# Decoder block in float32 on one core: two narrow score and mix matmuls with a shared left operand joined into one wide one, the parts added on VectorE; VectorE's order in a head changed

## Chip, cores and metric

The kernel runs on one core of one Trainium2 chip. The metric is device time in microseconds (us), the median of several executions; the profile is of one execution.

## What is computed

Sixteen sequences of 256 rows and 512 columns pass through three blocks, each with a residual and a layer norm over the row: causal attention with 16 heads of 128, a gated cross block against `ctx`, and a feed-forward block with ternary weights. Only the first block is touched. Cut to what matters:

```python
q = einsum('bpd,hde->bphe', x, W_Q) + b_Q      # k, v alike
scores = einsum('bqhe,bkhe->bhqk', q, k) / sqrt(128)
scores = where(causal, scores, -1e5)
attn = softmax(scores, axis=-1)
z = einsum('bkhe,bhqk->bqhe', v, attn)
x = layernorm(x + einsum('bqhe,hed->bqd', z, W_O) + b_O)
```

## The kernel before, in words

Every float32 operand of a product is split into a high part, rounded to float32r, and a low part, the rest. A product is three matmuls into the same PSUM region: high by high, high by low, low by high (`mm3`, L503 to L507; in the timeline the moving operand stands first, the stationary one second, so `psum<-k_lo,q_hi` is high q by low k). ScalarE writes the high part out of PSUM, adding the bias, and VectorE then writes the low one (`low`, L1096).

Attention runs over 4 groups of 4 heads, in each over the 16 batches (two per turn of a hardware loop, `over_groups`), in each over 4 heads: 256 heads in all. For one head TensorE issues, in `attend`:

- `scores`: query tile 0 (rows 0 to 127) against 128 keys, three matmuls of 128 columns, then query tile 1 against 256 keys, three of 256 columns, side by side in bank `ps_s`, columns 0 to 383;
- the q and k projections of the next head, 12 matmuls of 256 columns each;
- six matmuls of 512 columns: half of an output tile of the batch before (heads 0 and 1, `outputs`) or of a value tile of the next batch (heads 2 and 3, `values`);
- `transposes` (L554) of the probabilities, three tiles of 128 by 128, after a wait for `s_norm`;
- six more matmuls of 512 columns, the other half;
- `mix`, after a wait for `s_ptlo`: key tile 0, three matmuls of 256 columns, and key tile 1, three of 128 columns into columns 128 to 255 of bank `ps_z`.

VectorE's order in a head (`attend`, L1193 on): `row_max` (L1118: add the mask, scale and take the row's extreme, tile 0 then tile 1), `qk_lo` for the next head's q, `normalise` (L1124 to L1127: reciprocal of the row sum, two multiplications of `probs` in SBUF), `qk_lo` for k, `pt_split` (L1133), then `add_output` (L1145) or `v_split` (L1107), then `z_split`, which waits for ScalarE's `z_hi`. Where the weights of a group are being split, two to four `split_w` (L1092) stand between `row_max` and q's low part; in the last group row statistics stand there.

ScalarE's order: `exps` (L880, L882, with row sums), `qk_hi` for q and k (L867), `pt_split` (L889), perhaps `split_w` and `v_split` (L874), `z_split` (L896), and behind head 1 `sum_abs` (L904), which sums absolute values of a slice of the feed-forward weights that lies in `w_abs`.

GpSimd splits each batch's x (`split_x`, L401 and L403) when x has landed and the keys that still read the old one are done; that is in head 2, for the batch two ahead. In the first group it then adds the output bias to the residual (`add_bo`, L412, two instructions). The SP queue issues in each turn `load_x` (L294; in the first group also the residual, L288) and `load_abs` (L282) for two batches. `w_abs` has two buffers, so `load_abs` waits for `sum_abs` two batches back.

Of the kernel before, what the change touches and what calls it, by code (L numbers as in the profile page):

```python
# [18 lines left out]
P = 128  # L19
# [28 lines left out]
def after(events):  # L48


    return events + 1
# [67 lines left out]
def decoder_kernel(nc, t, out):  # L119
    with ExitStack() as ctx:  # L120
# [36 lines left out]
        k_hi = sb("k_hi", [P, SEQ], F32R, phase_a)  # L157
        k_lo = sb("k_lo", [P, SEQ], F32R, phase_a)
# [5 lines left out]
        pt_hi = sb("pt_hi", [P, KEYS], F32R, phase_a)  # L164
        pt_lo = sb("pt_lo", [P, KEYS], F32R, phase_a)
# [3 lines left out]
        w_abs = sb("w_abs", [P, 2, 3 * ABS_COLS], F32, phase_a)  # L169
# [83 lines left out]
        s_ctxdma = [sem(f"s_ctxdma{i}") for i in range(2)]  # L253
        s_const2, s_gdma = (sem(n) for n in "s_const2 s_gdma".split())
# [17 lines left out]
        def _(sp):  # L272
# [6 lines left out]
            def load_abs(b):  # L279
                if not b.start:  # L280
                    sp.wait_ge(s_abs, after(b.all - 1))
                sp.dma_start(w_abs[:, b.slot, :], pick(t["w_abs"].rearrange("b p n -> p b n"), b.all)  # L282
                             ).then_inc(s_absdma[b.slot], 16)
# [21 lines left out]
            def ahead(hg):  # L305
# [4 lines left out]
                load_abs(Batch(0, 0, hg + 1))  # L310
                load_x(Batch(1, 0, hg + 1), False)
                for u in range(RING, UNITS):
                    load_w(hg + 1, u)
                load_abs(Batch(1, 0, hg + 1))
# [73 lines left out]
        def _(pool):  # L388
            for group in progress, later:
# [111 lines left out]
        def _(pe):  # L501
# [37 lines left out]
            def scores(b, h):  # L539
# [3 lines left out]
                for qt in range(TPB):  # L543
                    q = [x[:, qt * P:(qt + 1) * P] for x in (q_hi, q_lo)]
                    k = [x[:, 0:(qt + 1) * P] for x in (k_hi, k_lo)]
                    mm = mm3(ps_s[:, qt * P:qt * P + (qt + 1) * P], q, k, qt == 0, qt == TPB - 1)
# [10 lines left out]
            def mix(b, h):  # L557
# [5 lines left out]
                for kt in range(TPB):  # L563
                    v = [x[:, b.slot, kt, h * DH:(h + 1) * DH] for x in (v_hi, v_lo)]
                    p = [x[:, 0:SEQ] if kt == 0 else x[:, SEQ:KEYS] for x in (pt_hi, pt_lo)]
                    mm = mm3(ps_z[:, kt * P:SEQ], v, p, kt == 0, kt == TPB - 1)
                mm.then_inc(s_z, 1)
# [281 lines left out]
        def _(act):  # L849
# [12 lines left out]
            def qk_hi(b, h, part):  # L862
# [4 lines left out]
                nc.scalar.activation((k_hi if part else q_hi)[:, :], (ps_k if part else ps_q)[:, 0:SEQ],  # L867
# [17 lines left out]
            def pt_split(b, h):  # L885
# [3 lines left out]
                nc.scalar.copy(pt_hi[:, :], ps_pt[:, 0:KEYS]).then_inc(s_pthi, 1)  # L889
# [681 lines left out]
```

## Time and profile before

| what | us |
|---|---|
| median of 3 runs | 2914.99 |
| lowest and highest | 2914.37, 2916.75 |
| span of the profiled execution | 2912.4 |
| TensorE busy in it | 2821.6 (97%) |
| VectorE, ScalarE, GpSimd busy | 1667.2, 1154.5, 404.5 |

Of the profiled execution the page has the span only, not a time of its own; the median of the runs is 2.6 us above the span. The busy time of TensorE is a sum of pipelined matmuls whose ends are modelled, so the distance from one start to the next says more than a duration does. A PEld row is a weight load. Attention ends at about 1957 us; the two other blocks take the rest.

### The profile page before, as it was taken

The numbers are of one execution on the slowest core, as the hardware profiler recorded it, in microseconds if no ns is written. First come the engines' busy times: TensorE is split into PE (matmuls) and PEld (weight loads), VectorE is DVE, ScalarE is ACT, GpSimd is POOL, SyncE is SP. The second block draws the span as 40 slices with busy tenths as digits, with TensorE's granted clock in tenths as the row PEclk, the third lists the DMA queues.
The fourth block names the chain that finished last, engine by engine and source line by source line (L and its number), as shares of the span: only waits on it lengthen the run. The fifth ranks groups of instructions, "written<-read, shape, count | busy, mean of one in ns | idle before, by whom it ended". The sixth has DMA issues, their size and how long they took to land.

```text
span 2912.4 us, 51448 instructions
## 1 busy us (share of the span) xinstructions
PE 2821.6 (97%) x17778; PEld 2472.9 (85%) x17778; DVE 1667.2 (57%) x4206; ACT 1154.5 (40%) x3038; POOL 404.5 (14%) x282
## 2 busy tenths in 40 slices
PE   7999999999999999999999999999899989999998
PEld 6888888888888888888888888878788877888886
DVE  5555555555555655555565565657677777444344
ACT  4444444444444544444454444435433322223231
POOL 2212111010010101101011010104422210000000
PEclk9999999999999999999999999999899999999999
DMA  3101111100001200000120000003200013000000
GB/s 128 49 33 49 33 33 62 42 27 18 20 25 33 70 18 21 24 18 27 33 71 19 18 27 18 20 26 101 87 29 29 14 36 84 29 15 14 14 14 29
DMA packets 45407, 106.21 MB, mean 36 GB/s; under 512 B 5169, under 2 KB 13617, under 8 KB 45105
## 3 DMA queue, kind: packets, MB, share of 16 engines
q1 hardware_dynamic: 45360, 105.62, 11.4%
q8 instruction: 26, 0.43, 0.1%
q14 instruction: 21, 0.16, 0.0%
HBM read 97.21 MB, written 8.39 MB: 36 GB/s over the span
## 4 chain that ended last, share of the span: by engine, by line
PE 67%; issue 21%; DVE 7%; ACT 4%; POOL 1%; DVEq 0%; DMA 0%; ACTq 0%; POOLq 0%
PE psum L505 21%; PE psum L507 20%; PE psum L506 20%; PE psum L554 3%; DVE probs L1127 2%; DVE q_lo L1096 1%; PE psum L615 1%; ACT q_hi L867 1%; DVE probs L1126 1%; ACT probs L882 1%; ACT z_hi L896 1%; DVE psum L1118 1%; DVE w_lo L1092 1%; PE psum L720 1%; ACT probs L880 0%
## 5 line engine op out<-in xcount | busy, mean ns | idle before, releaser
L507 PE MATMUL psum<-x_hi,w_lo 128*128 128x256 f32 x2048 | 580.1, 283 | 0.0
L505 PE MATMUL psum<-x_hi,w_hi 128*128 128x256 f32 x2048 | 579.6, 283 | 0.5 <-DVE w_lo L1092 0.5
L506 PE MATMUL psum<-x_lo,w_hi 128*128 128x256 f32 x2048 | 579.8, 283 | 0.0
L505 PEld LDWEIGHTS psum<-x_hi,w_hi 128*128 128x128 f32 x2048 | 392.6, 192 | 0.8 <-DVE w_lo L1092 0.7
L507 PEld LDWEIGHTS psum<-x_hi,w_lo 128*128 128x128 f32 x2048 | 392.8, 192 | 0.0
L506 PEld LDWEIGHTS psum<-x_lo,w_hi 128*128 128x128 f32 x2048 | 392.4, 192 | 0.0
L1096 DVE SCALAR_TENSOR_TENSOR q_lo<-psum,bias_all,q_hi 128x256 fp32r<-128x256 f32 x256 | 123.8, 484 | 307.8 <-ACT q_hi L867 307.8
L401 POOL CAST x_hi<-x_raw 128x1024 fp32r<-128x1024 f32 x63 | 67.8, 1076 | 1613.2 <-PE psum L507 1608.5
L806 PE MATMUL psum<-xt_hi,f_w 128*128 128x512 f32 x704 | 277.1, 394 | 7.9 <-DVE xt_lo L1231 6.2
L1133 DVE TENSOR_TENSOR pt_lo<-psum,pt_hi 128x384 fp32r<-128x384 f32 x256 | 142.7, 557 | 246.2 <-ACT pt_hi L889 246.2
L806 PE MATMUL psum<-xt_lo,f_w 128*128 128x512 f32 x704 | 275.6, 391 | 0.0
L889 ACT CAST pt_hi<-psum 128x384 fp32r<-128x384 f32 x256 | 122.7, 479 | 317.9 <-PE psum L554 317.9
L505 PE MATMUL psum<-w_hi,x_hi 128*128 128x512 f32 x512 | 214.0, 418 | 10.4 <-DVE w_lo L1092 8.6
L896 ACT ACTIVATE z_hi<-psum,bias_all 128x256 fp32r<-128x256 f32 x256 | 121.5, 475 | 239.9 <-PE psum L507 236.6
L505 PE MATMUL psum<-w_hi,z_hi 128*128 128x512 f32 x512 | 213.6, 417 | 1.9 <-DVE z_lo L1096 1.1
L880 ACT ACTIVATE probs<-psum,negmax 128x128 f32<-128x128 f32 x256 | 94.0, 367 | 280.6 <-DVE negmax L1118 280.6
L507 PE MATMUL psum<-w_hi,z_lo 128*128 128x512 f32 x512 | 202.8, 396 | 0.0
L507 PE MATMUL psum<-w_hi,x_lo 128*128 128x512 f32 x512 | 202.8, 396 | 0.0
L506 PE MATMUL psum<-w_lo,x_hi 128*128 128x512 f32 x512 | 202.7, 396 | 0.0
L506 PE MATMUL psum<-w_lo,z_hi 128*128 128x512 f32 x512 | 202.7, 396 | 0.0
L867 ACT ACTIVATE k_hi<-psum,bias_all 128x256 fp32r<-128x256 f32 x256 | 121.5, 475 | 147.8 <-PE psum L507 147.8
L1118 DVE CUSTOM_DVE_ANT_0 psum<-psum,mask 128x128 f32<-128x128 f32 (+1 forms) x512 | 172.0, 377 | 6.7 <-issue 6.0
(159 smaller groups left out, 6743.6 us busy)
## 6 DMA issues: line engine op xcount, KB each, us to landing
x_raw<-in_xT SPq DMA_DIRECT2D x64, 512.0 KB, 3.7
w_raw<-in_w_attn SPq DMA_DIRECT2D x64, 256.0 KB, 2.8
ctx_raw<-in_ctxT SPq DMA_DIRECT2D x32, 512.0 KB, 3.4
w_abs<-in_w_abs SPq DMA_DIRECT2D x64, 132.0 KB, 2.1
f_raw<-in_w_ffn SPq DMA_DIRECT2D x33, 256.0 KB, 3.0
acc<-in_x SPq DMA_DIRECT2D x16, 512.0 KB, 4.8
out<-y SPq DMA_DIRECT2D x32, 256.0 KB, 2.1
wgo_raw<-in_w_gate SPq DMA_DIRECT2D x1, 1024.0 KB, 4.9
```

The lines of the kernel that those rows point to most:

```text
L505: pe.matmul(out_ap, lh, rh, start=first, stop=False, skip_group_check=True)
L506: pe.matmul(out_ap, lh, rl, start=False, stop=False, skip_group_check=True)
L507: return pe.matmul(out_ap, ll, rh, start=False, stop=last, skip_group_check=True)
L554: mm = pe.transpose(ps_pt[:, i * P:(i + 1) * P], probs[:, i * P:(i + 1) * P], ident[:, :])
L806: mm = pe.matmul(bank[f % 2 * 2 + m].rearrange("p (j n) -> p j n", j=2), w, x[:, :, c, :], start=(c == 0 and i == 0), stop=(c == CH - 1 an ...
L867: nc.scalar.activation((k_hi if part else q_hi)[:, :], (ps_k if part else ps_q)[:, 0:SEQ], ACT.Identity, bias=bias_of(b, part, h)).then_in ...
L880: nc.scalar.activation(probs[:, 0:P], ps_s[:, 0:P], ACT.Exp, bias=negmax[:, 0:1], scale=-1.0, accum_out=rowsum[:, 0:1])
L889: nc.scalar.copy(pt_hi[:, :], ps_pt[:, 0:KEYS]).then_inc(s_pthi, 1)
L896: nc.scalar.activation(z_hi[:, b.slot, h, :], ps_z[:, 0:SEQ], ACT.Identity, bias=bias_of(b, 2, h)).then_inc(s_zhi, 1)
L1096: nc.vector.scalar_tensor_tensor(out=out_ap, in0=ps, scalar=bias_ap, in1=hi_ap.bitcast(F32), op0=ALU.add, op1=ALU.subtract).then_inc(done, 1)
L1118: nc.vector.tensor_tensor_reduce(s, s, mask[:, SEQ - (qt + 1) * P:SEQ], -SCALE, 3e38, ALU.add, ALU.min, negmax[:, qt:qt + 1]).then_inc(s_m ...
L1133: nc.vector.tensor_tensor(out=pt_lo[:, :], in0=ps_pt[:, 0:KEYS], in1=pt_hi[:, :].bitcast(F32), op=ALU.subtract).then_inc(s_ptlo, 1)
```

## The change

The two parts of k, and of the transposed probabilities, lie in one tile each (`k_hl`, `pt_hl`, high part first), so one moving operand can hold a high and a low block of 128 columns. Then:

- `scores`: for query tile 0 high q by (high k, low k) is one matmul of 2 x 128 columns. Its high half goes to columns 0 to 127 of `ps_s`, its low half to columns 384 to 511. Low q by high k (128 columns) and the three matmuls of tile 1 follow. Six matmuls become five.
- `mix`: for key tile 1 high v by (high p, low p) is one matmul of 256 columns into columns 128 to 383 of `ps_z`, its low half thus beside z in columns 256 to 383. Six become five.
- `row_max`: VectorE first adds the side block and the mask into `s_side` (128 columns), then handles tile 1, then tile 0 with `s_side` in the mask's place.
- ScalarE copies the side block of z to `z_side` (128 columns), VectorE adds it to z in PSUM (`z_sum`), and only then does ScalarE write `z_hi`.
- VectorE's order in a head becomes: `row_max`, the low part of the previous head's z, `normalise`, low q, `split_w` or statistics, low k, `pt_split`, `add_output` or `v_split`, `z_sum`. The last head's low z stands behind the loop.
- `w_abs` has one buffer. `load_abs` waits for `sum_abs` of the batch before; at a group's end the first `load_abs` stands behind the loads of all weights.

```diff
-            def load_abs(b):
-                if not b.start:
-                    sp.wait_ge(s_abs, after(b.all - 1))
+                if not (b.start and b.first):
+                    sp.wait_ge(s_abs, after(b.all))
...
+                main, side = ps_s[:, 0:P], ps_s[:, KEYS:KEYS + P]
+                both = ps_s[:, :].rearrange("p (g n) -> p g n", n=P)[:, 0:KEYS // P + 1:KEYS // P, :]
+                pe.matmul(both, q_hi[:, 0:P], k_hl[:, :, 0:P], start=True, stop=False, skip_group_check=True)
+                pe.matmul(main, q_lo[:, 0:P], k_hl[:, 0, 0:P], start=False, stop=False, skip_group_check=True)
+                mm = mm3(ps_s[:, P:KEYS], [x[:, P:SEQ] for x in (q_hi, q_lo)], [k_hl[:, i, :] for i in range(2)],
+                         False, True)
...
+                mm3(ps_z[:, 0:SEQ], v[0], [pt_hl[:, i, 0:SEQ] for i in range(2)], True, False)
+                pe.matmul(ps_z[:, P:KEYS].rearrange("p (i n) -> p i n", i=2), v[1][0], pt_hl[:, :, SEQ:KEYS],
+                          start=False, stop=False, skip_group_check=True)
+                pe.matmul(ps_z[:, P:SEQ], v[1][1], pt_hl[:, 0, SEQ:KEYS], start=False, stop=True,
+                          skip_group_check=True).then_inc(s_z, 1)
...
+                nc.scalar.copy(z_side[:, :], ps_z[:, SEQ:KEYS]).then_inc(s_side_z, 1)
+                act.wait_ge(s_zsum, after(n + 1))
                 act.nop(nofuse=True)
                 nc.scalar.activation(z_hi[:, b.slot, h, :], ps_z[:, 0:SEQ], ACT.Identity,
...
+                nc.vector.tensor_tensor(out=s_side[:, :], in0=ps_s[:, KEYS:KEYS + P], in1=mask[:, P:SEQ], op=ALU.add
+                                        ).then_inc(s_side_s, 1)
+                for qt in (1, 0):
...
+            def z_sum(b, h):
+                n = GH * b.all + h
+                dve.wait_ge(s_side_z, after(n + 1))
+                nc.vector.tensor_tensor(out=ps_z[:, P:SEQ], in0=ps_z[:, P:SEQ], in1=z_side[:, :], op=ALU.add
+                                        ).then_inc(s_zsum, 1)
```

The order of the instructions on three queues follows. Names: `s_...` is the semaphore waited for; ISA rows of L1118 and L1130 are the row extreme and its read-out; other ISA and REGISTER_ALU rows are waits and address arithmetic.

TensorE, mix of the first head and scores of the second, before:

```order
L505 MATMUL psum<-pt_hi,v_hi 128x256 [waits s_zlo,s_vlo,s_ptlo]
L506 MATMUL psum<-pt_lo,v_hi 128x256
L507 MATMUL psum<-pt_hi,v_lo 128x256
L505 MATMUL psum<-pt_hi,v_hi 128x128
L506 MATMUL psum<-pt_lo,v_hi 128x128
L507 MATMUL psum<-pt_hi,v_lo 128x128
L505 MATMUL psum<-k_hi,q_hi 128x128 [waits s_klo]
L506 MATMUL psum<-k_lo,q_hi 128x128
L507 MATMUL psum<-k_hi,q_lo 128x128
L505 MATMUL psum<-k_hi,q_hi 128x256
L506 MATMUL psum<-k_lo,q_hi 128x256
L507 MATMUL psum<-k_hi,q_lo 128x256
```

And now:

```order
L507 MATMUL psum<-pt_hl,v_hi 128x256 [waits s_zlo,s_vlo,s_ptlo]
L508 MATMUL psum<-pt_hl,v_hi 128x256
L509 MATMUL psum<-pt_hl,v_lo 128x256
L569 MATMUL psum<-pt_hl,v_hi 128x256
L571 MATMUL psum<-pt_hl,v_lo 128x128
L547 MATMUL psum<-k_hl,q_hi 128x2x128 [waits s_klo]
L548 MATMUL psum<-k_hl,q_lo 128x128
L507 MATMUL psum<-k_hl,q_hi 128x256
L508 MATMUL psum<-k_hl,q_hi 128x256
L509 MATMUL psum<-k_hl,q_lo 128x256
```

Twelve matmuls, six of them of 128 columns, have become ten, two of them of 128 columns.

VectorE, the third head of a batch, before:

```order
L1096 SCALAR_TENSOR_TENSOR z_lo<-psum,bias_all,z_hi 128x256
L1118 ISA psum,negmax<-psum,mask 128x128 [waits s_scores]
L1118 ISA negmax 128x1
L1118 ISA psum,negmax<-psum,mask 128x256
L1118 ISA negmax 128x1
L1101 REGISTER_ALU
L1096 ISA [waits s_qhi]
L1096 SCALAR_TENSOR_TENSOR q_lo<-psum,bias_all,q_hi 128x256
L1124 RECIPROCAL inv<-rowsum 128x2 [waits s_exp]
L1126 TENSOR_SCALAR probs<-probs,inv 128x128 [waits s_inv]
L1127 TENSOR_SCALAR probs<-probs,inv 128x256
```

And now:

```order
L1151 TENSOR_TENSOR psum<-psum,z_side 128x128 [waits s_side_z]
L1123 TENSOR_TENSOR s_side<-psum,mask 128x128 [waits s_scores]
L1130 ISA psum,negmax<-psum,mask 128x256
L1130 ISA negmax 128x1
L1130 ISA psum,negmax<-psum,s_side 128x128 [waits s_side_s]
L1130 ISA negmax 128x1
L1103 ISA [waits s_zhi]
L1103 SCALAR_TENSOR_TENSOR z_lo<-psum,bias_all,z_hi 128x256
L1136 RECIPROCAL inv<-rowsum 128x2 [waits s_exp]
L1138 TENSOR_SCALAR probs<-probs,inv 128x128 [waits s_inv]
L1139 TENSOR_SCALAR probs<-probs,inv 128x256
```

The low part of z has moved from ahead of the row extremes to behind them, the low part of q from ahead of the reciprocal to behind the last row.

SP queue, before the loop of the first group and its first half, before:

```order
L282 DMA w_abs<-in_w_abs 128x264 x2
L300 UNCONDITIONAL_BRANCH
L300 ISA
L294 ISA [waits s_x]
L294 DMA x_raw<-in_xT 128x1024
L287 ISA
L288 ISA [waits s_accin0]
L288 DMA acc<-in_x 128x1024
L282 ISA [waits s_abs]
L282 DMA w_abs<-in_w_abs 128x264
```

And now:

```order
L284 DMA w_abs<-in_w_abs 128x264
L284 DMA w_abs<-in_w_abs 128x264 [waits s_abs]
L302 UNCONDITIONAL_BRANCH
L302 ISA
L296 ISA [waits s_x]
L296 DMA x_raw<-in_xT 128x1024
L289 ISA
L290 ISA [waits s_accin0]
L290 DMA acc<-in_x 128x1024
L283 REGISTER_ALU
L284 ISA [waits s_abs]
L284 DMA w_abs<-in_w_abs 128x264
```

The rows of the loop are the same, but each wait for `s_abs` is for one batch later, and what stands behind it (the next batch's x) waits with it.

## Rows read from the trace of the kernel before

**Rows 1.** The page: busy time, chain that ended last.

```profile
PE 2821.6 (97%) x17778; PEld 2472.9 (85%) x17778; DVE 1667.2 (57%) x4206; ACT 1154.5 (40%) x3038; POOL 404.5 (14%) x282
...
PE 67%; issue 21%; DVE 7%; ACT 4%; POOL 1%; DVEq 0%; DMA 0%; ACTq 0%; POOLq 0%
```

**Rows 2.** Timeline (start us, us), TensorE, a mix and the scores after.

```profile
1108.01 0.22 PE L505 MATMUL psum<-pt_hi,v_hi 128*128 128x128 f32 x1
1108.07 0.28 PE L506 MATMUL psum<-pt_lo,v_hi 128*128 128x128 f32 x1
...
1108.29 0.28 PE L505 MATMUL psum<-k_hi,q_hi 128*128 128x128 f32 x1
...
1108.80 0.28 PE L506 MATMUL psum<-k_lo,q_hi 128*128 128x256 f32 x1
...
1109.04 0.28 PE L505 MATMUL psum<-x_hi,w_hi 128*128 128x256 f32 x1
```

**Rows 3.** Timeline, third head of a batch, from the previous mix's end.

```profile
1100.37 0.27 PE L507 MATMUL psum<-pt_hi,v_lo 128*128 128x128 f32 x1
...
1100.83 0.47 ACT L896 ACTIVATE z_hi<-psum,bias_all 128x256 fp32r<-128x256 f32 x1 [1.73 <-PE psum L507]
...
1101.44 0.48 DVE L1096 SCALAR_TENSOR_TENSOR z_lo<-psum,bias_all,z_hi 128x256 fp32r<-128x256 f32 x1 [0.52 <-ACT z_hi L896]
...
1101.85 0.28 DVE L1118 CUSTOM_DVE_ANT_0 psum<-psum,mask 128x128 f32<-128x128 f32 x1
...
1102.24 0.33 SPq L282 DMA_DIRECT2D w_abs<-in_w_abs  x1
...
1102.61 0.37 ACT L880 ACTIVATE probs<-psum,negmax 128x128 f32<-128x128 f32 x1 [0.53 <-DVE negmax L1118]
...
1103.20 0.33 SPq L294 DMA_DIRECT2D x_raw<-in_xT  x1
...
1103.32 0.20 ACT L882 ACTIVATION_READ_ACCUMULATOR probs<-psum,negmax 128x1 f32 x1
```

**Rows 4.** Timeline, the same head, up to its transposes.

```profile
1104.41 1.04 POOL L401 CAST x_hi<-x_raw 128x1024 fp32r<-128x1024 f32 x1 [26.50 <-PE psum L507]
1104.43 0.15 DVE L1124 RECIPROCAL inv<-rowsum 128x2 f32<-128x2 f32 x1
...
1104.62 0.91 DVE L1126 TENSOR_SCALAR probs<-probs,inv 128x128 f32<-128x128 f32 x1
...
1105.27 0.39 PE L507 MATMUL psum<-w_hi,x_lo 128*128 128x512 f32 x1
1105.45 0.34 DVE L1127 TENSOR_SCALAR probs<-probs,inv 128x256 f32<-128x256 f32 x1
...
1105.85 0.55 PE L554 MATMUL psum<-ident,probs 128*128 128x128 f32 x3 [0.19 <-DVE probs L1127]
```

**Rows 5.** Timeline, the third head of another batch.

```profile
226.98 1.11 POOL L401 CAST x_hi<-x_raw 128x1024 fp32r<-128x1024 f32 x1 [24.04 <-PE psum L507]
227.12 1.13 DVE L1127 TENSOR_SCALAR probs<-probs,inv 128x256 f32<-128x256 f32 x1
...
227.84 0.39 PE L507 MATMUL psum<-w_hi,x_lo 128*128 128x512 f32 x1
```

**Rows 6.** Timeline, TensorE, entry into the transposes of a first head.

```profile
242.94 0.39 PE L507 MATMUL psum<-w_hi,z_lo 128*128 128x512 f32 x1
...
243.16 0.50 PE L554 MATMUL psum<-ident,probs 128*128 128x128 f32 x3
```

**Rows 7.** Waits over the whole span (total us, times, longest us).

```profile
POOL x_hi L401 <- PE psum L507: 1608.5, 62, 28.4
```

**Rows 8.** The page, DMA issues: KB each, us to landing.

```profile
x_raw<-in_xT SPq DMA_DIRECT2D x64, 512.0 KB, 3.7
```

**Rows 9.** Groups by form, GpSimd, 100 to 1900 us.

```profile
L403 POOL TENSOR_TENSOR x_lo<-x_raw,x_hi 128x1024 fp32r<-128x1024 f32 x60 | 147.1, 2452 | 4.8
...
L412 POOL TENSOR_TENSOR acc<-acc,bo_rows 128x512 f32 x22 | 27.9, 1289 | 0.0
```

More of the change, by code:

```diff
@@ L279, in load_abs @@
             def load_abs(b):
-                if not b.start:
-                    sp.wait_ge(s_abs, after(b.all - 1))
-                sp.dma_start(w_abs[:, b.slot, :], pick(t["w_abs"].rearrange("b p n -> p b n"), b.all)
+                if not (b.start and b.first):
+                    sp.wait_ge(s_abs, after(b.all))
+                sp.dma_start(w_abs[:, 0, :], pick(t["w_abs"].rearrange("b p n -> p b n"), b.all)
                              ).then_inc(s_absdma[b.slot], 16)
@@ L313, in ahead @@
                     load_w(hg + 1, u)
+                load_abs(Batch(0, 0, hg + 1))
                 load_abs(Batch(1, 0, hg + 1))
@@ L388, in _ @@
         def _(pool):
-            for group in progress, later:
+            for group in progress + beside, later:
                 for s in group:
@@ L562, in mix @@
                 pe.wait_ge(s_zlo, after(n))
[L563 to L567, printed above, removed]
+                v = [[x[:, b.slot, kt, h * DH:(h + 1) * DH] for x in (v_hi, v_lo)] for kt in range(TPB)]
+                mm3(ps_z[:, 0:SEQ], v[0], [pt_hl[:, i, 0:SEQ] for i in range(2)], True, False)
[3 more added lines that the diff above has]
+                          skip_group_check=True).then_inc(s_z, 1)
             def outputs(b, tt, part):
@@ L866, in qk_hi @@
                 act.nop(nofuse=True)
-                nc.scalar.activation((k_hi if part else q_hi)[:, :], (ps_k if part else ps_q)[:, 0:SEQ],
+                nc.scalar.activation(k_hl[:, 0, :] if part else q_hi[:, :], (ps_k if part else ps_q)[:, 0:SEQ],
                                      ACT.Identity, bias=bias_of(b, part, h)
@@ L902, in sum_abs @@
                 for m in range(3):
-                    piece = w_abs[:, b.slot, m * ABS_COLS:(m + 1) * ABS_COLS]
+                    piece = w_abs[:, 0, m * ABS_COLS:(m + 1) * ABS_COLS]
                     mm = nc.scalar.activation(piece, piece, ACT.Abs, accum_out=pick(wsum, b.all)[:, m:m + 1])
@@ L1101, in qk_lo @@
                 dve.wait_ge(s_khi if part else s_qhi, after(n + 1))
-                low((k_lo if part else q_lo)[:, :], (ps_k if part else ps_q)[:, 0:SEQ], bias_of(b, part, h),
-                    (k_hi if part else q_hi)[:, :], s_klo if part else s_qlo)
+                low(k_hl[:, 1, :] if part else q_lo[:, :], (ps_k if part else ps_q)[:, 0:SEQ], bias_of(b, part, h),
+                    k_hl[:, 0, :] if part else q_hi[:, :], s_klo if part else s_qlo)
             def v_split(b, tt):
@@ L1194, in attend @@
                     row_max(b, h)
+                    if h:
+                        z_split(b, h - 1)
+                    elif not (b.start and b.first):
+                        z_split(b.prev(), GH - 1)
+                    normalise(b, h)
+                    more = not (b.end and h + 1 == GH)
+                    nb, nh = (b, h + 1) if h + 1 < GH else (b.next(), 0)
+                    if more:
+                        qk_lo(nb, nh, 0)
                     if isinstance(b.hg, int) and b.hg == GROUPS - 1 and not b.first:
@@ L1206, in attend @@
                             split_w(b.hg + 1, u)
-                    more = not (b.end and h + 1 == GH)
-                    nb, nh = (b, h + 1) if h + 1 < GH else (b.next(), 0)
-                    if more:
-                        qk_lo(nb, nh, 0)
-                    normalise(b, h)
                     if more:
```

30 lines of the change are left out of this document (15 added, 15 removed).

## The prediction

> **What bounds the kernel.** I read the page first. TensorE is busy 97% of the span, and it holds 67% of the chain that ended last; the 21% called issue are its own steps from one matmul to the next [rows 1]. VectorE at 57% and ScalarE at 40% have room [rows 1]. So in attention a slot taken from TensorE is time, as long as three things that TensorE waits for still come early enough in each head: the normalised probabilities (transposes), the low part of the transposed ones (mix), the low part of k (scores). Then I read the timeline of single heads.
>
> **Term 1: two slots fewer per head.** I take distances from start to start. The 128-column matmuls from 1108.07 to 1108.29 are two steps in 0.22 us, 0.11 each; the 256-column ones from 1108.80 to 1109.04 are two in 0.24, 0.12 each [rows 2]. A matmul of 128 columns thus costs nearly what one of 256 does. Per head four narrow ones (0.44) become two wide ones (0.24): 0.20 less. Times 256 heads: **-51.2 us**. The other eight are the same matmuls as before.
>
> Two doubts about this price. First, one narrow step, 1108.01 to 1108.07, is 0.06 [rows 2]. It stands where a wide matmul came before, and the stream of narrow ones runs at 0.11, so I take 0.06 as a start noted early. The Trainium skill (TensorE: Matmul & The Clock Gate, section Back-to-back issue gap) gives about 81 ns for a sustained 128-column matmul with its weight load; by that term 1 would be 256 x (0.324 - 0.24) = 21.5 us. The trace has 0.11 and decides. Second, the scores' wide matmul writes two blocks 256 columns apart, which no row of this trace shows. From below: nothing extra, as it moves 256 columns. From above: as dear as two narrow ones, 0.22, so 256 x 0.10 = 25.6 us of term 1 lost. I take the lower end, since each block is 128 columns in a row, and keep the upper as a rival.
>
> **The chain to the transposes.** Call t the start of the mix's last matmul (1100.37 in the head read). Before: z_hi at t+0.46, z_lo at t+1.07, the row extremes at t+1.48, the exponentials from t+2.24 to t+3.15 [rows 3]. Now, with 128 columns at 0.28 on VectorE and 0.37 on ScalarE [rows 3]: the side copy of z from t+0.46 to t+0.83; `z_sum` after the same hop of 0.14 at t+0.97 until t+1.25; the side addition of scores at about t+1.2, next in VectorE's pipeline; the extremes 0.22 later, at t+1.4; the exponentials 0.76 after these, as before, at t+2.2. That is no later than before, because z_lo has moved behind the extremes. They end at t+3.1; a hop of 0.14, the reciprocal (0.19 to the next start [rows 4]) and the two multiplications (0.28 and 0.34) are done at about t+4.0. TensorE came to the transposes at 1105.27 + 0.22, t+5.12 [rows 4]; now 0.1 earlier, t+5.02. A plain head has 1 us of slack, so side copy, side additions and `z_sum` cost nothing; if that slack were gone, they would cost their 0.8 us a head. In the head after `sum_abs`, z_hi starts at about t+1.3, 0.84 later than before, and with the same 1.41 from z_hi to the `w_abs` load behind it [rows 3] the exponentials wait until about t+2.5; the last multiplication ends at t+4.3. Slack 0.75 us.
>
> Low q now comes after the probabilities, low k after that, at about t+5.0. `pt_split` starts about 1.1 us after the transposes begin, at t+6.1, and its distance to the mix is unchanged. So nothing there, except where `split_w` stands ahead of low k: with three of them low k ends about 0.5 us too late, with four about 1.1. Those same heads now wait at the transposes instead, so I set the three turns from group to group at zero, 3 us either way for the range.
>
> **Term 2: a collision that goes away.** In the third head of a batch GpSimd's cast of x starts when the keys are done and takes 1.04 to 1.11 us. VectorE's multiplications stand still for it: 0.91 for the narrow one, though the wide one behind it takes 0.34, or 1.13 for the wide one itself [rows 4, 5]. The transposes then start 0.58 after the last wide matmul, where a head without the collision has 0.22 [rows 4, 6]: 0.36 lost. In the other kind the multiplication ends at 228.25, against 227.84 + 0.22 = 228.06 for TensorE [rows 5]: 0.2 to 0.25. The matmul behind the transposes steps 0.05 later in both. Mean 0.335; GpSimd waits for the keys 62 times [rows 7], so there are 62: 20.8 us.
>
> With the change the collision leaves its place twice over. The multiplications are over by t+4.3 and begin at t+3.7, and the x of this batch isn't there yet. `load_abs` waits for `sum_abs` of the batch before, and the x load behind it on SP goes out at t+3.3 to t+3.7, where before that moment served the x of one batch later [rows 3]. It lands 3.7 us later [rows 8], at t+7.0 to t+7.4, the end of the head. The cast then runs in the fourth head's first microsecond, the subtraction behind it (2.45 [rows 9]) until that head's t+3.4 to t+3.8, and the values that need it are four heads off. The multiplications of the fourth head want to start at t+3.45 and would at worst end at t+4.4: inside the slack. **-20.8 us.** In the first group two bias additions of 1.29 us each follow on GpSimd [rows 9]. One gets in between the two multiplications, which then end at about t+5.4 instead of t+5.02: 14 x 0.4 = **+5.6 us**.
>
> **Term 3: the end.** After the last mix there is no cover. Side copy 0.37, hop 0.14, sum 0.28, hop 0.04: **+0.8 us**. At the first group's start the later `w_abs` load is not waited for.
>
> **Sum.** -51.2 - 20.8 + 5.6 + 0.8 = -65.6 us. Made against the profiled execution's span of 2912.4 that is 2846.8; the 2.6 us from there to the median stay, so 2914.99 - 65.6 = **2849.4 us**. Its own range is 2842 to 2858: no price for GpSimd in the first group and 3 us less at the turns below, 8 us of small waits above.
>
> **Rivals.**
> - *The collision only moves.* The multiplications of the fourth head wait for GpSimd's subtraction in all groups, as dearly as the cast did. For it: the subtraction may hold VectorE as the cast does, and it ends near the time they start. Against: 1 us of slack there. Then term 2 is zero in place of -15.2: 2864.6. Chance 0.16.
> - *Two blocks cost two slots.* 2849.4 + 25.6 = 2875.0. Nothing in the trace speaks for it. The Trainium skill (SBUF — State Buffer, section Door 1: The DMA port swizzle, in its note on cachelines) says that any non-contiguous PSUM pattern significantly slows down matmuls; no run here shows that. Chance 0.10.
> - *The narrow slot is really short.* If 0.06 [rows 2] were the price of a narrow matmul, four would cost 0.24 like the two wide ones, and term 1 would be zero: 2900.6. Against it stand the steps of 0.11. Chance 0.06.
> - *Slower: the hand-over chain outgrows the slack.* TensorE to ScalarE to VectorE to ScalarE for z, with the extremes behind it on VectorE. It decides from where the chain is 1.0 us longer than worked out in every head, and eats the whole gain from 1.0 + 65.6/256 = 1.26 us. At 1.4 us each head waits 0.4: 256 x 0.4 = 102 us on 2849, so about 2952. All its hops are in rows, and none is near that. Chance 0.03.
>
> **How the numbers follow.** My forecast has 0.63, the rivals 0.16, 0.10, 0.06 and 0.03, and 0.02 is left for a sum near zero. The predicted time is the forecast's, 2849 us. The range takes in its own bounds with 2 us more below, the moved collision, and of the two-block case the part where a block costs less than a whole slot: 2840 to 2870. What it leaves out is most of 0.10, 0.06 and 0.05. All but the last two of these are faster by more than 0.2% (6 us, about what a measurement of this kernel can tell from no change): faster 0.95, same 0.02, slower 0.03.
>
> **What would show it.** TensorE: ten matmuls from mix to projections in about 1.2 us instead of 1.42, the step after `k_hl,q_hi` of two blocks 0.12 and not 0.22. The waits of the transposes for the probabilities gone except in the first group and the heads with `split_w`. The x load landing at the third head's end and the cast right behind it. The exponentials at t+2.2 in plain heads. I am wrong if the transposes wait in most heads, or if the wide matmuls step by more than 0.12.

## The result and the profile after

The changed kernel takes 2873.38 us (median of four runs, 2868.54 to 2875.41), the kernel before beside it 2915.87 (2914.37 to 2917.89). The ratio is 0.9852, 95% interval 0.9841 to 0.9863. Faster, as forecast, but by 42 us where 66 were forecast, and 3 us above the range.

The page of the changed kernel, with the counterparts of [rows 1] and the row of a queue that carries instructions (packets, MB, share), which had 21 packets before:

```profile
span 2866.7 us, 51521 instructions
...
PE 2768.7 (97%) x17266; PEld 2432.3 (85%) x17266; DVE 1765.4 (62%) x4718; ACT 1216.3 (42%) x3294; POOL 400.9 (14%) x282
...
q14 instruction: 32, 0.25, 0.0%
...
PE 73%; issue 20%; DVE 4%; ACT 2%; POOL 1%; DMA 1%; DVEq 0%; ACTq 0%; POOLq 0%; SPq 0%
```

TensorE has 512 matmuls fewer (17778 before [rows 1]), two a head. Its timeline (start us, us) over a mix and the scores after it, as [rows 2], then the next two heads' first matmul of scores:

```profile
1095.38 0.31 PE L507 MATMUL psum<-pt_hl,v_hi 128*128 128x256 f32 x1
...
1095.77 0.28 PE L569 MATMUL psum<-pt_hl,v_hi 128*128 128x256 f32 x1
1095.89 0.22 PE L571 MATMUL psum<-pt_hl,v_lo 128*128 128x128 f32 x1
1095.95 0.33 PE L547 MATMUL psum<-k_hl,q_hi 128*128 128x256 f32 x1
1096.11 0.22 PE L548 MATMUL psum<-k_hl,q_lo 128*128 128x128 f32 x1
1096.17 0.34 PE L507 MATMUL psum<-k_hl,q_hi 128*128 128x256 f32 x1
1096.35 0.28 PE L508 MATMUL psum<-k_hl,q_hi 128*128 128x256 f32 x1
1096.47 0.28 PE L509 MATMUL psum<-k_hl,q_lo 128*128 128x256 f32 x1
1096.59 0.28 PE L507 MATMUL psum<-x_hi,w_hi 128*128 128x256 f32 x1
...
1103.31 0.34 PE L547 MATMUL psum<-k_hl,q_hi 128*128 128x256 f32 x1
...
1110.52 0.33 PE L547 MATMUL psum<-k_hl,q_hi 128*128 128x256 f32 x1
```

Ten matmuls take 1.21 us, from 1095.38 to 1096.59. The scores alone take 0.64 where they took 0.75 (1108.29 to 1109.04 [rows 2]). The matmul of two blocks (L547) fits into that: nothing extra is left for it. A head takes 7.21 us here (1103.31 to 1110.52).

So I measured every head in the trace, from its first matmul of scores to the next head's, and took off what an undisturbed head takes: 7.40 us before and 7.20 after, in both 0.17 more for the first head of a batch. What remains is time lost to waits or a slower clock:

| time lost in attention, us | before | after |
|---|---|---|
| third heads of a batch, all groups but the turns | 17.8 | 0.3 |
| fourth heads, first group | 0.1 | 5.9 |
| first batch of all | 3.6 | 6.1 |
| three turns from group to group | 7.5 | 25.5 |
| all heads, with the small rest | 29.6 | 37.8 |

The gain of 0.20 a head is there, and the collision of the third heads is gone. The turns ate 18 us of it.

Two limits of this table. The profiled execution of the changed kernel is the fastest of its four (2868.54, 4.8 us below the median), and its span is 45.7 us shorter than the one before, not 42.5: 42.7 of that lie between the first and the last scores of attention, the rest ahead of them and behind. And the 2.5 us of the first batch of all can't be put down to the change: by the same count it loses 2.9, 5.2 and 5.5 us in e9, e10 and e4 below, three kernels that differ by no more than two small instructions a head.

What TensorE waits for in the changed kernel, over the whole span (total us, times, longest us); before, the mix waited 4.6 us in 4 times for the low transposed probabilities:

```profile
PE psum L507 <- DVE pt_hl L1145: 15.0, 12, 1.9
PE psum L507 <- DVE w_lo L1099: 14.3, 5, 8.6
...
PE psum L558 <- DVE probs L1139: 9.3, 13, 2.8
```

**A turn, up close.** First VectorE, GpSimd, TensorE and ScalarE in the changed kernel, in the third head of the last batch of a group (it starts at 957.67). In brackets: idle before, and what ended it.

```profile
961.49 1.04 POOL L403 CAST x_hi<-x_raw 128x1024 fp32r<-128x1024 f32 x1 [18.49 <-PE psum L509]
...
962.61 2.49 POOL L405 TENSOR_TENSOR x_lo<-x_raw,x_hi 128x1024 fp32r<-128x1024 f32 x1
962.79 0.47 DVE L1103 SCALAR_TENSOR_TENSOR q_lo<-psum,bias_all,q_hi 128x256 fp32r<-128x256 f32 x1
963.18 3.67 DVE L1099 TENSOR_TENSOR w_lo<-w_raw,w_hi 128x512 fp32r<-128x512 f32 x3
...
965.70 0.50 PE L507 MATMUL psum<-w_hi,x_hi 128*128 128x512 f32 x1 [1.53 <-DVE w_lo L1099]
...
966.78 0.47 DVE L1103 SCALAR_TENSOR_TENSOR k_hl<-psum,bias_all,k_hl 128x256 fp32r<-128x256 f32 x1
967.17 0.55 DVE L1145 TENSOR_TENSOR pt_hl<-psum,pt_hl 128x384 fp32r<-128x384 f32 x1
...
967.77 0.39 PE L507 MATMUL psum<-pt_hl,v_hi 128*128 128x256 f32 x1 [1.10 <-DVE pt_hl L1145]
...
968.45 0.62 ACT L865 CAST w_hi<-w_raw 128x512 fp32r<-128x512 f32 x1 [3.95 <-DMA w_raw<-in_w_attn]
```

The same head in the kernel before:

```profile
980.02 1.89 DVE L1092 TENSOR_TENSOR w_lo<-w_raw,w_hi 128x512 fp32r<-128x512 f32 x3
981.83 0.47 DVE L1096 SCALAR_TENSOR_TENSOR q_lo<-psum,bias_all,q_hi 128x256 fp32r<-128x256 f32 x1
...
982.00 1.04 POOL L401 CAST x_hi<-x_raw 128x1024 fp32r<-128x1024 f32 x1 [26.52 <-PE psum L507]
```

Before, the three low weights were done just ahead of GpSimd's split of x, 1.89 us for three. Now they stand between low q and low k, and start inside it. GpSimd's subtraction ends at 962.61 + 2.49 = 965.10; 965.10 plus the undisturbed 1.89 is 966.99, and the three end at 966.85. So the first of them stood still until the subtraction was about over. The Trainium skill (SBUF — State Buffer, section SBUF: two separate sides) has this as a rule: VectorE, with two inputs in SBUF, and GpSimd take one pair of ports in turn, whole instructions at a time, and the loser blocks; by that rule, the trace agrees. TensorE first waits 1.53 us for the first of these low weights, which a value tile reads. Low k starts 3.6 us after the low weights (963.18 to 966.78), the low transposed probabilities come behind it, and the mix waits another 1.10. With the undisturbed 0.68 for the first and 1.89 for all three both would have been ready before TensorE came to them, at 964.17 and 966.67. The ring of raw weights is freed later too, so ScalarE's next cast stands 3.95 us for its DMA.

The head before this one (950.34 to 957.67) has the same order and three low weights too, but no work of GpSimd beside them:

```profile
954.23 1.89 DVE L1099 TENSOR_TENSOR w_lo<-w_raw,w_hi 128x512 fp32r<-128x512 f32 x3
```

It loses 0.13 us, where the third heads of the three last batches lose 3.5 to 4.0 (0.4 before). So it is the meeting with GpSimd that costs, not the new order by itself.

Next the first head of a group's second batch. Stretches (us; busy time and instructions of PE, PEld, DVE, ACT, POOL; granted clock; DMA share, GB/s), then timeline rows:

```profile
492.20:499.00 6.80, 6.13 (x26) 5.39 (x25) 4.36 (x15) 2.66 (x8) 0.00 (x0) 0.50 0.39 116
1437.70:1444.50 6.80, 6.31 (x26) 5.49 (x26) 4.18 (x13) 2.67 (x8) 0.00 (x0) 0.50 0.32 116
1000.00:1007.30 7.30, 5.59 (x34) 4.45 (x33) 6.47 (x19) 3.19 (x9) 1.61 (x1) 1.00 0.00 1
1007.33:1010.90 3.57, 3.57 (x18) 3.57 (x19) 0.30 (x1) 0.74 (x2) 0.00 (x0) 0.54 0.01 2
```

```profile
1006.50 0.39 PE L507 MATMUL psum<-pt_hl,v_hi 128*128 128x256 f32 x1 [1.71 <-DVE pt_hl L1145]
...
1010.46 0.41 PE L508 MATMUL psum<-x_lo,w_hi 128*128 128x256 f32 x1
1010.67 0.41 PE L509 MATMUL psum<-x_hi,w_lo 128*128 128x256 f32 x1
...
1011.00 0.29 DVE L1123 TENSOR_TENSOR s_side<-psum,mask 128x128 f32<-128x128 f32 x1 [3.05 <-issue]
```

Two further things follow. After a wait of 1.71 us and the mix, TensorE's granted clock is at the half level, 1.2 GHz, for about 3.5 us; at two of the three turns it is there for 6.8 us (the first two stretches, in the third and fourth heads of a group's last batch). A matmul of 256 columns then steps by 0.21 (1010.46 to 1010.67), not 0.12. And VectorE stands idle for 3.05 us without waiting for anything the profile knows ("issue") ahead of this group's first row extremes. That happens twice, in the first head of the second batch of the middle two groups. Each time VectorE has just taken the branch back of the outer loop (L105, at 1007.73 here); before, no idle stretch labelled issue was over 0.4 us there.

### The profile page after: what moved, and what is told of

Its sections match the earlier page's. It is cut to its first block, busy times and chain, and to the rows that moved or that the text cites. A ratio compares the mean times of both kernels' runs of the same rounds, so it can differ in the third digit from the quotient of the medians.

```text
span 2866.7 us, 51521 instructions
## 1 busy us (share of the span) xinstructions
PE 2768.7 (97%) x17266; PEld 2432.3 (85%) x17266; DVE 1765.4 (62%) x4718; ACT 1216.3 (42%) x3294; POOL 400.9 (14%) x282
## 4 chain that ended last, share of the span: by engine, by line
PE 73%; issue 20%; DVE 4%; ACT 2%; POOL 1%; DMA 1%; DVEq 0%; ACTq 0%; POOLq 0%; SPq 0%
PE psum L507 22%; PE psum L509 21%; PE psum L508 21%; PE psum L558 3%; PE psum L547 1%; PE psum L569 1%; PE psum L620 1%; DVE w_lo L1099 1%; DVE probs L1139 1%; PE psum L571 1%; PE psum L725 1%; PE psum L548 1%; DMA w_raw<-in_w_attn 0%; ACT w_hi L865 0%; ACT probs L887 0%
## 5 line engine op out<-in xcount | busy, mean ns | idle before, releaser
L1145 DVE TENSOR_TENSOR pt_hl<-psum,pt_hl 128x384 fp32r<-128x384 f32 x256 | 142.7, 557 | 235.7 <-ACT pt_hl L894 235.7
L403 POOL CAST x_hi<-x_raw 128x1024 fp32r<-128x1024 f32 x63 | 65.9, 1045 | 1580.1 <-DMA x_raw<-in_xT 1495.0
L894 ACT CAST pt_hl<-psum 128x384 fp32r<-128x384 f32 x256 | 123.3, 482 | 294.6 <-PE psum L558 294.5
L1479 DVE TENSOR_TENSOR hid<-psum,sig 128x512 f32<-128x512 f32 x88 | 60.8, 691 | 200.0 <-ACT sig L1073 199.9
L872 ACT ACTIVATE k_hl<-psum,bias_all 128x256 fp32r<-128x256 f32 x256 | 122.0, 477 | 129.7 <-PE psum L509 129.6
L811 PEld LDWEIGHTS psum<-xt_hi,f_w 128*128 128x128 f32 x704 | 132.8, 189 | 41.2 <-DVE xt_lo L1254 6.7
L1114 DVE TENSOR_TENSOR v_lo<-psum,v_hi 128x512 fp32r<-128x512 f32 x128 | 88.5, 692 | 126.3 <-ACT v_hi L879 126.3
```

What stands on the lines that cost most here:

```text
L403: nc.gpsimd.tensor_copy(hi, x_raw[:, b.slot, :]).then_inc(s_xhi, 1)
L811: mm = pe.matmul(bank[f % 2 * 2 + m].rearrange("p (j n) -> p j n", j=2), w, x[:, :, c, :], start=(c == 0 and i == 0), stop=(c == CH - 1 an ...
L872: nc.scalar.activation(k_hl[:, 0, :] if part else q_hi[:, :], (ps_k if part else ps_q)[:, 0:SEQ], ACT.Identity, bias=bias_of(b, part, h)). ...
L894: nc.scalar.copy(pt_hl[:, 0, :], ps_pt[:, 0:KEYS]).then_inc(s_pthi, 1)
L1114: nc.vector.tensor_tensor(out=v_lo[:, b.slot, tt, :], in0=ps_v[:, :], in1=v_hi[:, b.slot, tt, :].bitcast(F32), op=ALU.subtract).then_inc(s ...
L1145: nc.vector.tensor_tensor(out=pt_hl[:, 1, :], in0=ps_pt[:, 0:KEYS], in1=pt_hl[:, 0, :].bitcast(F32), op=ALU.subtract).then_inc(s_ptlo, 1)
```

## The experiments

Eleven kernels, in four sets, each with its own runs of the kernel before (2914.5 to 2915.8 us), so the runs of before differ by 1.3 us from set to set. The changed kernel's own four runs spread over 6.9 us, so a difference from its median is good to about 3 us. "Time lost" is that of the table above.

### e1: the weights' low parts ahead of the normalisation

```diff
                         z_split(b.prev(), GH - 1)
+                    if b.first and not (h == 0 and b.start):
+                        for u in SPLIT_FIRST[h - 1] if h else SPLIT_LAST[GH - 1]:
+                            split_w(b.hg, u)
+                    ...
                     normalise(b, h)
                     ...
                         qk_lo(nb, nh, 0)
                     ...
-                    if b.first and not (h == 0 and b.start):
-                        for u in SPLIT_FIRST[h - 1] if h else SPLIT_LAST[GH - 1]:
-                            split_w(b.hg, u)
-                    ...
                     if more:
                         qk_lo(nb, nh, 1)
```

> The changed kernel with one part put back: VectorE's split_w (and the row statistics stay where they are) runs before normalise again, behind the row extremes and low z. My theory: the missing 24 us are lost at the three turns from group to group and at the first group's first batch, because low k and the low part of the probabilities stand behind split_w; with split_w ahead the turns cost about 2 us each as before and the time falls by 15 to 22 us, to 2851 to 2858. Rival (the single w_abs buffer makes the weight loads late): the turns stay at 8 to 10 us each, 2870 to 2875. Rival (the joined matmuls themselves cost more than one slot): no change at the turns matters, 2870 to 2875.

Measured: 2858.94 us (2857.83 to 2860.27), ratio 0.9808 [0.9792, 0.9824], so 14.4 us less than the changed kernel, and 0.9 above what I expected. Time lost at the turns falls from 25.5 to 10.7 us. In the same third head the low weights are back at the undisturbed length:

```profile
958.27 1.88 DVE L1099 TENSOR_TENSOR w_lo<-w_raw,w_hi 128x512 fp32r<-128x512 f32 x3
960.07 0.15 DVE L1136 RECIPROCAL inv<-rowsum 128x2 f32<-128x2 f32 x1
960.26 0.87 DVE L1138 TENSOR_SCALAR probs<-probs,inv 128x128 f32<-128x128 f32 x1
```

Where `split_w` stands is the largest part of the miss, because of what it meets there. Now a multiplication of the probabilities meets GpSimd (0.87 in place of 0.29), and costs 0.43 to 0.51 us a turn.

### e8: the weights' low parts behind the low transposed probabilities

```diff
                     pt_split(b, h)
+                    if b.first and not (h == 0 and b.start):
+                        for u in SPLIT_FIRST[h - 1] if h else SPLIT_LAST[GH - 1]:
+                            split_w(b.hg, u)
+                    ...
```

> The changed kernel with split_w behind the low part of the probabilities. If the loss at the turns is only that this low part stands behind split_w, the mix no longer waits and the turns cost 2 to 3 us each, about 2857. Rival (the ring of four weight buffers: VectorE's later split_w lets SP load later, ScalarE waits for the weights with low z's chain behind it, and GpSimd's x split blocks split_w): the waits move to the transposes of the next head and the time stays at 2868 or above.

Measured: 2876.68 us (2875.06 to 2877.31), ratio 0.9866: no better than the changed kernel. The waits only move, to the transposes:

```profile
PE psum L558 <- DVE probs L1139: 28.0, 21, 3.2
```

That is the rival that I had set down for it, and not the 2857 of my theory. Of the three places tried, the one ahead of the normalisation costs least.

### e2 and e3: one of the two joins alone

e2 puts back the six matmuls of scores and leaves out the side addition of `row_max`:

```diff
-                pe.matmul(both, q_hi[:, 0:P], k_hl[:, :, 0:P], start=True, stop=False, skip_group_check=True)
-                pe.matmul(main, q_lo[:, 0:P], k_hl[:, 0, 0:P], start=False, stop=False, skip_group_check=True)
+                mm3(ps_s[:, 0:P], [x[:, 0:P] for x in (q_hi, q_lo)], [k_hl[:, i, 0:P] for i in range(2)], True, False)
```

e3 puts back the six of the mix and leaves out the side copy and `z_sum`:

```diff
-                pe.matmul(ps_z[:, P:SEQ], v[1][1], pt_hl[:, 0, SEQ:KEYS], start=False, stop=True,
-                          skip_group_check=True).then_inc(s_z, 1)
+                mm3(ps_z[:, P:SEQ], v[1], [pt_hl[:, i, SEQ:KEYS] for i in range(2)], False, True).then_inc(s_z, 1)
```

> The changed kernel with the scores of query tile 0 in three matmuls of 128 columns again and without the side addition. By the slot price (0.12 us for one wide, 0.11 for each narrow one) the time rises by 256 x 0.10 = 26 us, to about 2899. Rival (a matmul with two output blocks costs two slots): it rises by under 3 us.

> The changed kernel with key tile 1 of the mix in three matmuls of 128 columns again and without side copy and z_sum. By the slot price the time rises by 26 us, to about 2899. Rival (the hand-over of z from TensorE to ScalarE to VectorE and back costs time at the turns, in the collisions or at the end): it rises by clearly less, 15 to 20 us.

Measured: e2 2890.01 us (2884.7 to 2891.22), ratio 0.9911 [0.9894, 0.9927]; e3 2889.93 (2886.97 to 2892.11), ratio 0.9917 [0.9900, 0.9933]. Each is 16.6 us above the changed kernel, not the 26 that I expected of each by its half of term 1. In the traces each head does get its 0.1 back (the stretch of scores is 0.74 in e2 against 0.64, that of the mix 0.675 in e3 against 0.57, all from start to start). The rest is offset in part by time lost, 30.9 us in e2 and 30.0 in e3 against 37.8: in the first group's fourth heads 3.2 us in e2 and 1.9 in e3, against 5.9, and in both VectorE's idle 3 us are gone. The rival that I had set down for e3, that the hand-over of z costs time, is not needed for its 16.6, since e2, which keeps that hand-over, comes out the same. So a slot taken from TensorE is worth its 0.1 us only where the engines behind it keep up.

### e4: the kernel before, with the normalisation ahead of low q

```diff
+                    normalise(b, h)
                     if more:
                         qk_lo(nb, nh, 0)
-                    normalise(b, h)
-                    if more:
                         qk_lo(nb, nh, 1)
```

> The kernel before with one edit: normalise stands ahead of low q on VectorE. Nothing else, so w_abs keeps two buffers and x comes early. My theory: the multiplications of a batch's third head then run from about 3.5 to 4.05 us after the mix's last matmul, just ahead of GpSimd's cast at 4.04, and the collision is gone: 15 to 21 us less than before, 2895 to 2900. Rival (the cast still comes first for some of them, and only the late x load removed the collision): 0 to 8 us less.

Measured: 2893.04 us (2891.42 to 2894.37), ratio 0.9926 [0.9909, 0.9942], the kernel before beside it 2914.49: 21.5 us less, from two lines' order, just past the 15 to 21 that I expected. The collision of the third heads is term 2: their time lost falls from 17.8 to 0.6 us without any join, and that of the turns from 7.5 to 4.7. One buffer for `w_abs` and the later x are not needed for it. TensorE's clock stays up and no idle stretch of VectorE labelled issue is over 0.4 us at the row extremes.

### e5 and e6: x loaded ahead of the weights for the sums

```diff
                     for c in (2, 3):
                         load_x(Batch(c, it, hg), residual)
-                        load_abs(Batch(c, it, hg))
+                        load_abs(Batch(c - 1, it, hg))
```

e5 is this on the changed kernel, e6 on e1.

> The changed kernel with one part of SP's order altered: in the loop each x load is followed by the w_abs load of the batch before, so that x goes out one batch earlier, as in the kernel before, with w_abs still in one buffer. My theory: the only steady loss left by the late x is in the first group, where the two bias additions on GpSimd stand in the way of the fourth head's multiplications (5.9 us over its heads). It goes, and the third head's multiplications are over before the cast: 5 to 7 us less than the changed kernel, about 2867. Rival (the late x is what removed the collision in the third head): 48 to 62 heads wait about 0.33 us again, 10 to 20 us more, 2884 or above.

> Both: split_w ahead of normalise and x early. If the two losses are separate they add up: 2859 less 6, about 2853. If the late x also sets when the turns wait, it is below 2850.

Measured: e5 2863.33 us (2861.8 to 2865.41), ratio 0.9822 [0.9805, 0.9838]; e6 2848.04 (2845.59 to 2848.44), ratio 0.9767 [0.9751, 0.9783]. x is there a head earlier, so GpSimd no longer works beside the fourth heads' multiplications: the first group's loss there falls from 5.9 to 0.2 us in e5. What it looked like in the changed kernel:

```profile
229.89 0.40 DVE L1138 TENSOR_SCALAR probs<-probs,inv 128x128 f32<-128x128 f32 x1
...
230.16 2.58 POOL L414 TENSOR_TENSOR acc<-acc,bo_rows 128x512 f32 x2
230.21 1.40 DVE L1139 TENSOR_SCALAR probs<-probs,inv 128x256 f32<-128x256 f32 x1
```

The second multiplication, 0.35 elsewhere, lasts 1.40 behind the first bias addition. The two repairs gain 14.4 and 10.0 alone and 25.3 together, so they are two causes and not one. In the traces, the first batch of all left out, the time lost falls by 14.8, 5.8 and 21.5 us. So e1's gain is all in rows, but of e5's 10.0 (5 to 7 were expected) some 4 are in none: part of it may be that the changed kernel's median lies 4.8 above its profiled execution. e6's 2848 is below the 2850 that I had named as the sign of a late x that also sets the waits of the turns; but the turns lose 25.9 us in e5 and 25.5 in the changed kernel, so it doesn't.

### e7: the low part of z behind the normalisation where weights are split

```diff
+                    late = h and (b.first and SPLIT_FIRST[h - 1] or b.last and not b.end)
                     if h:
-                        z_split(b, h - 1)
+                        if not late:
+                            z_split(b, h - 1)
                     ...
                     normalise(b, h)
+                    if late:
+                        z_split(b, h - 1)
```

> As the run before with one more step: in the heads 2 to 4 of a batch that have split_w, low z stands behind normalise, so that the probabilities come 0.4 us earlier. My theory: with four units of split_w the transposes wait 1.9 us in the run with splits ahead, and TensorE's granted clock then falls to half for the next head, 1.7 us more; a wait of 1.0 us in the kernel with only normalise moved had no such fall. With the wait at 1.4 or less the fall is gone: 5 to 7 us less than the run before, about 2846. Rival (the clock falls all the same): 1 to 2 us less.

Measured: 2845.05 us (2843.83 to 2845.7), ratio 0.9760 [0.9744, 0.9777]: faster than both kernels, 28 us below the changed one, but 3.0 below e6 where I expected 5 to 7. I had put 1.7 us in the next head down to a fall of the clock; neither e1's nor e6's trace has such a fall at a turn, and what is lost there is VectorE's idle stretch, which stays. Time lost in attention is 12.5 us. What is left at the turns shows VectorE's idle stretch by itself, with the clock at 1.00:

```profile
524.22 0.29 DVE L1123 TENSOR_TENSOR s_side<-psum,mask 128x128 f32<-128x128 f32 x1 [2.77 <-issue]
...
525.63 0.49 PE L507 MATMUL psum<-w_hi,z_hi 128*128 128x512 f32 x1 [1.36 <-DVE z_lo L1103]
```

```profile
520.00:524.00 4.00, 3.94 (x34) 3.80 (x32) 0.90 (x2) 1.25 (x3) 0.00 (x0) 1.00 0.01 2
524.00:528.00 4.00, 2.63 (x15) 2.05 (x14) 2.78 (x11) 2.01 (x7) 0.00 (x0) 1.00 0.01 2
```

Low z stands behind the row extremes that start late, and TensorE's output matmuls wait for it. These two heads lose 1.7 and 1.9 us.

### e9, e10, e11: only VectorE's program made longer

On e4, which has none of the additions. e9 clears two numbers of each row of `inv`, an instruction each; e10 has one such instruction a head; e11 has four, each for half the rows:

```diff
                     pt_split(b, h)
+                    for i in range(2):
+                        nc.vector.memset(inv[:, i:i + 1], 0.0)
```

> e4 (the kernel before with the normalisation ahead of low q) with two VectorE instructions more in every head: they clear one number of inv each, behind the low transposed probabilities, where VectorE has slack, and change no result. Theory (length of VectorE's program): in the changed kernel VectorE stands idle for about 3.2 us at the first row extremes of a group that the loop runs, twice in the run, because its program in the loop grew by two instructions a head; it holds the additions and nothing else of the change is needed for it. Then it must appear here too: two idle stretches of about 3 us labelled issue at the row extremes, TensorE about 1.7 us late in two heads, 3.5 us on e4's 2893.0, so 2896 to 2897. Rival (the side addition itself, or its wait, is what stalls there): no such idle stretch, 2893, and the line's largest issue wait stays at 0.4.

> As the run with two instructions more in every head, with one. Two of my runs that had one instruction a head more than the kernel before had no stall (joined scores alone, joined mix alone). Theory (length): no idle stretch of 3 us, 2893. Rival (any growth costs in proportion): a stall of 1.5 us at the same two places, or about 2895.

> As the run with two instructions more in every head, with four (each clears a quarter of the numbers of inv). That run had no stall, so the theory of length stands only if the bound lies between two and about four more a head; the changed kernel has two more a head, and ten of other kinds that the order shows as waits. Theory (length, with a bound just above): two or more idle stretches of about 3 us labelled issue at the first row extremes of a group in the loop, and 3.5 to 7 us more than the runs with one and two, which are 2893; so 2897 to 2900. Rival (length has no part in it; the stall belongs to the changed kernel's own instructions or to where they stand): largest issue wait 0.4 again, and 2893 to 2894. If the rival holds, the cause of the stall stays open.

Measured: e9 2892.7 us (2890.65 to 2892.86), ratio 0.9921 [0.9908, 0.9935]; e10 2893.6 (2890.13 to 2894.29), ratio 0.9923 [0.9909, 0.9936]; e11 2895.95 (2895.17 to 2897.49), ratio 0.9933 [0.9916, 0.9949]. My expectation for e9 missed: two more do not bring the stall, four do. For e11 the stall came as the theory of length said, but cheaper than the 3.5 to 7 us expected (2897 to 2900). VectorE's waits labelled issue at the row extremes, first e9, then e11:

```profile
DVE psum L1118 <- issue: 6.1, 23, 0.4
```

```profile
DVE psum L1118 <- issue: 11.9, 26, 3.0
```

And e11's timeline at the start of both looped groups:

```profile
538.10 0.30 DVE L1118 CUSTOM_DVE_ANT_0 psum<-psum,mask 128x128 f32<-128x128 f32 x1 [3.02 <-issue]
...
540.63 0.55 PE L554 MATMUL psum<-ident,probs 128*128 128x128 f32 x3 [1.68 <-DVE probs L1127]
...
1018.06 0.30 DVE L1118 CUSTOM_DVE_ANT_0 psum<-psum,mask 128x128 f32<-128x128 f32 x1 [2.91 <-issue]
...
1020.59 0.55 PE L554 MATMUL psum<-ident,probs 128*128 128x128 f32 x3 [1.65 <-DVE probs L1127]
```

The two waits of TensorE make 3.3 us, the medians of e11 and e9 differ by 3.25, those of e11 and e10 by 2.35, and the queue that had 21 packets in e9 has 31 in e11, as in e7. Small instructions that compute nothing needed make the same stall at the same place. So it comes from the length of VectorE's program. The changed kernel has only two computing instructions a head more, like e9, but also one more row of waiting a head. If all of VectorE's records are counted, waits and address arithmetic too, a turn of the inner loop (eight heads) has 143 in the kernel before and e4, 151 in e10, 152 in e2, 159 in e9 and 160 in e3, all without the stall, and 168 in the changed kernel and e1 and 175 in e11, with it. The bound lies between 160 and 168. Whether it is the length of the loop or its place in the program was not tried. The Trainium skill (Runtime: NRT & Kernel Launch, section Instruction fetch mechanics) says that an engine's instructions are fetched in blocks and that a taken branch to a block no longer held stalls until it is fetched; the runs fit that and don't prove it.

## Why the prediction was right and wrong

**Term 1 was right.** 51.2 us were forecast; a plain head is 0.20 shorter. The two rivals on its price are out: the two-block matmul costs no second slot, and the 0.06 step is no price of a narrow matmul. It appears again where L571 follows a wide one (1095.89 to 1095.95), as a start noted early. The sign asked for, a step of 0.12 behind `k_hl,q_hi` of two blocks, did not come as it was worded: that step is 0.16, but the next one, behind a narrow matmul, is 0.06, and together they are 0.22, a wide and a narrow slot. The Trainium skill's rule on non-contiguous PSUM patterns (SBUF — State Buffer, section Door 1: The DMA port swizzle) is not borne out here, for two blocks of 128 columns each.

**Term 2 was right.** 20.8 forecast for 62 heads. Those outside the turns, 56 of them, lose 17.8 before and 0.3 now; the six at the turns lose 0.4 each before, which makes 20.2 in all. Half of these six are where the new collision sits, so the table has them in its row on the turns. The cast waits for x's DMA now (1495.0 us in 59 waits), as worked out.

**The price of the first group was right**: 5.6 forecast, 5.9 measured, by the mechanism named. But it wasn't a necessary price: e5 takes it back.

**The hand-over chain was right, and shorter than worked out.** The third head of a batch in the changed kernel, behind `sum_abs`:

```profile
219.46 0.22 PE L571 MATMUL psum<-pt_hl,v_lo 128*128 128x128 f32 x1
...
221.57 0.35 ACT L885 ACTIVATE probs<-psum,negmax 128x128 f32<-128x128 f32 x1
...
222.90 0.35 DVE L1139 TENSOR_SCALAR probs<-probs,inv 128x256 f32<-128x256 f32 x1
```

From the mix's last matmul at t = 219.46 the exponentials start at t + 2.11 and the last multiplication ends at t + 3.79; forecast for this head were t + 2.5 and t + 4.3. The medians of second heads are t + 1.94 and t + 3.64, against t + 2.2 and t + 4.0 forecast for a plain head. The slower rival, and the collision that only moves in all groups, are out.

**Term 3 was right.** 0.8 us forecast; behind the last mix TensorE waits 1.78 us where it waited 1.14, 0.64 more.

**The failed step is the sentence on the turns**: "so I set the three turns from group to group at zero, 3 us either way". They cost 18.0 us. Since term 2 had counted six of its 62 heads there, 2.0 us, that is 20.0 more than forecast. In the profiled execution it is as much as the whole miss, 19.9 us (45.7 gained in place of 65.6); smaller ones cancel, above all 2.5 us in the first batch against 3.8 less than forecast ahead of and behind the heads. The median misses by 24.0: the other three runs of the changed kernel were 4 to 7 us slower than the profiled one, and no trace shows where. The text before it saw that low k would be late, by 0.5 with three `split_w` and 1.1 with four, and priced them from undisturbed durations. Four things were missing or too small:

- The low weights meet GpSimd's split of x at the turns: 3.67 us in place of 1.89. I had looked for GpSimd beside the multiplications only. The third and fourth heads of the three last batches lose 15.6 us together, 1.2 before. With e1's order they lose 1.4, and the median falls by 14.4 us.
- Part of these 15.6 is the clock, which falls to the half level for 6.8 us at two turns. e1 puts no price on this alone, since it removes the wait and the fall together, but the three turns do: with the fall the two heads lose 5.8 and 5.7 us, without it 4.1, though TensorE's waits there are no shorter. So a fall costs about 1.6 us. The third fall, beside VectorE's idle stretch, adds nothing that can be seen: that head loses 1.7, the same head of the turn before, at full clock, 2.0.
- VectorE's program grew past a length from which two groups start with 3 us of idle time: 3.3 us in e11, 3.6 in e7, 3.1 more than before in the changed kernel.
- The heads with four `split_w` lose 2.1 us each, 1.5 before: 1.7 us for the three turns. Most of that price was there before. It can be lowered: with the low part of z behind the normalisation in heads that split weights, e7 is 3.0 us below e6.

The clock and the length of the program could not be seen in the profile of before, but the first could: GpSimd's cast at 982.00 begins 0.09 us after the low weights end (980.02 + 1.89). A distance that small is no slack, when the change moves one side of it.

e7 comes to 2845.05, where the forecast was 2849.4. The forecast held 5.6 us for the first group, which the early x takes back; without them it would be 2843.8. So with the order repaired and x early the kernel reaches what I forecast for the change itself.

## What to carry to other kernels

When a change reorders one engine's steps, price the rare heads, with their extra steps, one by one against every engine that was seen to hold this one up, and not only the common head; here 11 heads of 256 cost 18 us. Two operations that must not meet are best kept apart by an early load or an order that holds, not by chance timing. A loop body can grow past a length from which the branch back stalls; compare the idle time labelled issue at its first instructions, and count what each added helper puts into the program.

## What the hardware showed that I had not expected

- A VectorE subtraction with two inputs in SBUF, begun while GpSimd subtracts 128 x 1024, waits for all of it: three of them 3.67 us, alone 1.88.
- The granted clock fell to the half level for 6.8 us where a wait of 1.54 us was followed by one of 0.5 to 0.7, and for about 3.5 us behind one of 1.71 by itself. It stayed full behind e11's waits of 1.68 and 1.65, e7's of 1.36, and in the changed kernel behind 1.53 followed by 1.10 and twice behind 1.72 by itself; in e2 it fell behind single waits of 1.40 and 1.41. What decides between them stays open.
- Such a fall for 6.8 us cost about 1.6 us of time, in two turns of three otherwise alike.
- Two small clearing instructions a head more on VectorE cost nothing, four brought 2.9 to 3.0 us of idle time behind each branch back of the outer loop. By VectorE's records in eight heads the bound lies between 160 and 168.
